# Latent attention: scores and maxima as products in two row tiles of 64, with the maximum subtracted by a product of its own

## The chip, the core and the metric

The kernel runs on one core of one Trainium2 chip. The metric is the device time of one execution in microseconds. Three runs of the kernel before gave 1570.2, 1570.38 and 1571.42 us; their median is 1570.38 us.

## The reference, cut to what matters

The program is four transformer layers over x of 16 rows (batch) by 56 tokens by 256 channels. Each layer has a cross attention to a context and a feed-forward part. Layers 1 and 2 use a latent attention: every batch row has its own context of 1500 keys of 64 numbers, rotated by position, and 16 heads of 64-number queries (896 query columns for 56 tokens) that have been folded with the weights. Per batch row the attention computes

```
s = q_h . k                    # 64 numbers deep, 896 queries x 1500 keys
w = exp(s - max over the keys of s)
o = (w . v) / (sum over the keys of w)      # v is 64 wide
```

The keys and queries are kept as a rounded part (fp32r, one pass on TensorE) and the rest, so that s = whole.whole + low.whole + whole.low.

## The kernel before, in words

Everything runs in `latent_attention` (line 1578), called for layers 1 and 2, and in the stage ahead of each (`queries_plain`, line 1229, for layer 1; `queries_roped`, line 1388, for layer 2), which also prepares batch row 0 through the class `LatentFirst` (line 936). Each engine has its own list of work, written out by hand; semaphores tie the lists together; a stage ends with a barrier of all engines.

Per batch row b, TensorE (`pe`) works through 12 score tiles of 125 keys (t = 0 to 11) in two halves of 6. A half is a stretch of 6 score tiles and then 6 `attend` steps that sum the weighted values. I call the first the score stretch. `scores` (L1739) makes one tile: for each half h of the 448 query columns a product with `kA` (whole keys in partitions 0-63, low keys in 64-127) and `qA` (whole queries, twice), and one with `kB` (whole keys, and ones in 32 of the other partitions) and `qB` (low queries, and the negated maxima in a mask), both 128 partitions deep. So the maximum is subtracted inside the second product. That is 4 products of 448 columns a tile, into two banks of `psS`; `psS` has two such pairs of banks, so tile t waits until ScalarE's exponential of tile t-2 is done (L1746). ScalarE takes one exponential of 125x896 per tile (L1815).

Between the score tiles TensorE also makes the products for the maxima of batch row b+1 (`score_for_max`, L1726): 21 products of 500 columns, 7 blocks of 128 queries by 3 thirds of the keys, with the table `AFTER` (L1587) saying how many follow each tile. Each lands in one of the three banks of `psW`, VectorE reduces it to a column of maxima (`maximum`, L1832), and the next product into that bank waits for that (L1731). After the first `attend` of the first half the output of row b-1 is turned on TensorE (`turn_output`), after the first `attend` of the second half the 7 columns of maxima are turned (`turn_maxima`) and VectorE spreads them over `qB` (`take_maxima`, L1847); the first score tile of the next row waits for that.

An `attend` (L1753) is 14 products in two column tiles (of 64 output partitions). The profile counts 28 matmuls, since an fp32 product is issued as two.

GpSimd rotates the keys of a pair of batch rows (`rope_keys`: three products L1081 and three sums L1086), the values of a row (`rope_rows`: L1104, L1109, L1113), and makes the low parts (`low_keys` L1096, `low_queries` L1697). SyncE moves whole and low keys and queries into `kA`, `kB`, `qA`, `qB` by DMA, and loads the columns of the context into `rawT`, of which there are two.

In the stage ahead of layer 1 GpSimd's list is `rope_keys(0)`, `low_keys(0)`, `fill` (which clears `kB`), `empty_queries`, `low_queries`, `rope_rows(0)`, `rope_keys(1)`. The maxima of row 0 are made in that stage for layer 1, and at the start of the attention, alone (`maxima_alone`), for layer 2.

## Time and profile before

| | before |
|---|---|
| median of three runs | 1570.38 us |
| span of the profiled execution, first to last instruction | 1566.5 us |
| TensorE matmuls busy | 1490.3 us (95%) |
| TensorE weight loads busy | 1208.7 us (77%) |
| VectorE busy | 886.1 us (57%) |
| ScalarE busy | 666.8 us (43%) |
| GpSimd busy | 641.9 us (41%) |
| mean granted TensorE clock | 0.988 of full speed |

The profiled execution has no time of its own beside its span; the runs' median is 3.9 us above the span, which is what lies around the first and the last instruction.

Read so: TensorE is busy nearly the whole span, yet a matmul's busy time in this profile runs past the start of the next one, so the pace is read from the distance between starts. The two latent attentions take from 161.6 to 580 us and from 835.6 to 1256 us of the span, a bit over half of it.

### The profile page before, as it was taken

The page shows a single profiled execution, that of the slowest core. Times are in us where ns is not written, and L with a number is a line of the kernel's source. Part 1 is how long each engine was busy: PE and PEld are TensorE (multiplying, and loading weights), DVE is VectorE, ACT ScalarE, POOL GpSimd, SP SyncE. Part 2 cuts the span into 40 slices and gives each one's busy share as a digit, 9 for nine tenths or more (in the row PEclk, how much of TensorE's full clock was granted, in tenths as well). Part 3 has the DMA queues.
Part 4 walks back from the last instruction along what each step waited for, and adds up shares of the span by engine and source line. Part 5 has one row for each costly group of instructions (what it writes and reads, how often), then busy time and mean ns, then how long its engine had stood idle before and what let it go on. Part 6 is the DMA issues. An engine that isn't in the chain of part 4 may idle for free. (4 is left out here: it accounts for less than half of the span.)

```text
span 1566.5 us, 39639 instructions
## 1 busy us (share of the span) xinstructions
PE 1490.3 (95%) x17164; PEld 1208.7 (77%) x17164; DVE 886.1 (57%) x1602; ACT 666.8 (43%) x973; POOL 641.9 (41%) x458
## 2 busy tenths in 40 slices
PE   7999999999999999889998999999999999898998
PEld 4684888888888877676666888888888878855566
DVE  6853656565656526876547555565656253477112
ACT  4544544444444433552013444544454424255221
POOL 1209565446544100635965644654462007221101
PEclk9999999999999999999999999999999999999999
DMA  7145654565454112214045546545632031082302
GB/s 170 80 109 119 152 137 106 124 136 128 106 127 100 39 51 78 90 65 121 1 88 126 128 114 139 113 101 111 142 71 65 3 93 32 1 304 81 105 21 67
DMA packets 67101, 154.47 MB, mean 99 GB/s; under 512 B 15228, under 2 KB 44476, under 8 KB 66192
## 3 DMA queue, kind: packets, MB, share of 16 engines
q1 hardware_dynamic: 66160, 150.10, 38.3%
q8 instruction: 136, 2.23, 0.6%
q0 software_dynamic: 768, 1.84, 0.4%
q14 instruction: 37, 0.30, 0.1%
HBM read 87.51 MB, written 5.51 MB: 59 GB/s over the span
## 5 line engine op out<-in xcount | busy, mean ns | idle before, releaser
L1815 ACT ACTIVATE latent_w<-latent_psS 125x896 f32<-125x896 f32 x384 | 352.0, 920 | 408.9 <-PE latent_psS L1750 405.7
L1836 DVE TENSOR_REDUCE latent_psW<-latent_psW 128x1 f32<-128x500 f32 x630 | 403.6, 682 | 216.1 <-PE latent_psW L1732 215.3
L1760 PEld LDWEIGHTS latent_psO<-latent_val,latent_w 125*64 125x64 f32 x10752 | 324.2, 138 | 26.5 <-issue 13.0
L1760 PE MATMUL latent_psO<-latent_val,latent_w 125*64 125x65 f32 x10752 | 340.2, 223 | 1.5 <-issue 1.5
L1749 PE MATMUL latent_psS<-latent_qA,latent_kA 128*125 128x448 f32 x768 | 289.5, 377 | 3.9 <-DVE latent_qB L1853 2.4
L1750 PE MATMUL latent_psS<-latent_qB,latent_kB 128*125 128x448 f32 x768 | 281.9, 367 | 0.0
L1732 PE MATMUL latent_psW<-latent_kA,latent_qA 128*128 128x500 f32 x642 | 206.3, 392 | 2.1 <-DVE latent_mx L1840 2.1
L1749 PEld LDWEIGHTS latent_psS<-latent_qA,latent_kA 128*125 128x125 f32 x768 | 142.8, 186 | 31.5 <-ACT latent_w L1815 4.6
L1750 PEld LDWEIGHTS latent_psS<-latent_qB,latent_kB 128*125 128x125 f32 x768 | 143.0, 186 | 19.9
L1732 PEld LDWEIGHTS latent_psW<-latent_kA,latent_qA 128*128 128x128 f32 x642 | 121.2, 189 | 14.7 <-DVE latent_mx L1840 3.6
L1081 POOL TENSOR_TENSOR latent_rawT<-latent_rawT,latent_ropeT 128x1000 f32<-128x1000 f32 x48 | 110.7, 2334 | 41.7 <-DVE all_xn L279 33.6
L1113 POOL TENSOR_TENSOR latent_val<-latent_raw,latent_turned_half 125x768 f32<-125x768 f32 x32 | 58.9, 1841 | 154.8 <-PE latent_psO L1760 152.7
L1697 POOL TENSOR_TENSOR latent_ql<-latent_q,latent_qh 128x448 fp32r<-128x448 f32 x30 | 34.2, 1141 | 159.4 <-ACT latent_qh L1806 159.2
L1547 DVE TENSOR_TENSOR q_u_roped<-q_ps_g,q_rope 128x448 f32<-128x448 f32 x96 | 53.2, 616 | 43.3 <-PE q_ps_g L1474 21.7
L1557 POOL TENSOR_TENSOR q_u_roped<-q_u_roped 128x448 f32<-128x448 f32 x48 | 54.2, 1156 | 53.4 <-DVE q_u_roped L1547 53.1
L1104 POOL TENSOR_TENSOR latent_turned_half<-latent_raw,latent_rope 125x384 f32<-125x384 f32 x64 | 63.4, 1012 | 24.3 <-DMA latent_raw<-in_ctx 24.2
L1858 DVE RECIPROCAL latent_rec<-latent_psO 128x7 f32<-128x7 f32 x32 | 6.6, 205 | 116.5 <-PE latent_psO L1760 116.5
L1096 POOL TENSOR_TENSOR latent_rawT<-latent_rawT,latent_high 128x1500 fp32r<-128x1500 f32 x16 | 54.1, 3384 | 20.2 <-ACT latent_high L1125 20.2
L1109 POOL TENSOR_TENSOR latent_raw<-latent_raw,latent_rope 125x768 f32<-125x768 f32 x32 | 59.1, 1847 | 2.4
L1086 POOL TENSOR_TENSOR latent_rawT<-latent_rawT 128x500 f32<-128x500 f32 x48 | 59.3, 1264 | 0.0
L1919 PE MATMUL out_ps<-latent_fold,latent_q 128*112 128x256 f32 x256 | 57.4, 380 | 1.8 <-PEq L1644 1.8
L1919 PEld LDWEIGHTS out_ps<-latent_fold,latent_q 128*112 128x112 f32 x256 | 44.3, 177 | 11.0 <-issue 2.0
(433 smaller groups left out, 2173.6 us busy)
## 6 DMA issues: line engine op xcount, KB each, us to landing
latent_qA<-latent_qh SPq DMA_DIRECT2D x128, 112.0 KB, 2.4
latent_rawT<-in_ctx_cols SPq DMA_DIRECT2D x32, 375.0 KB, 5.4
latent_rawT<-in_ctx_cols SPq DMA_DIRECT2D x64, 187.5 KB, 5.8
latent_raw<-in_ctx SPq DMA_DIRECT2D x32, 375.0 KB
latent_kA<-latent_high SPq DMA_DIRECT2D x32, 375.0 KB, 3.7
latent_kB<-latent_high SPq DMA_DIRECT2D x32, 375.0 KB, 5.3
latent_kA<-latent_rawT SPq DMA_DIRECT2D x32, 375.0 KB, 6.2
experts_wgu<-in_L_gu SPq DMA_DIRECT2D x8, 1024.0 KB, 15.6
```

The source lines that it names most:

```text
L1081: pool.tensor_tensor(x[:, :, at], x[:, :, at], self.ropeT[:, :, at], ALU.mult).then_inc(self.product, 1)
L1086: pool.tensor_tensor(x[:, 0, at], x[:, 0, at], x[:, 1, at], ALU.add).then_inc(self.keys_roped, 1)
L1104: last = pool.tensor_tensor(self.turned_half[:, :, lo:lo + 32], self.raw[b % 2][:, :, hi:hi + 32], self.rope[:, 1, :, lo:lo + 32], ALU.mult)
L1109: pool.tensor_tensor(self.raw[b % 2][:, :, :], self.raw[b % 2][:, :, :], self.rope[:, 0, :, :], ALU.mult).then_inc(self.roped, 1)
L1113: pool.tensor_tensor(self.val[b % 2][:, :, 0:DC], self.raw[b % 2][:, :, :], self.turned_half[:, :, :], ALU.add).then_inc(self.val_ready, 1)
L1732: pe.matmul((spare if alone and j % 2 else psW)[:, m, 0:THIRD], qA[u][:, j * 128:(j + 1) * 128], kA[u][:, n.part(m)], start=True, stop=Tru ...
L1749: pe.matmul(to[:, h, 0:GH], kA[u][:, at], qA[u][:, h * GH:(h + 1) * GH], start=True, stop=False)
L1750: last = pe.matmul(to[:, h, 0:GH], kB[u][:, at], qB[b % 2][:, h * GH:(h + 1) * GH], start=False, stop=True)
L1760: last = pe.matmul(sums[r:r + 64, c, :], w[t % ROUND][:, queries_of(c, r):queries_of(c, r) + 64], val[b % 2][:, t, :], start=(t == 0 and c ...
L1815: act.activation(w[t % ROUND][:, :].rearrange("p (h n) -> p h n", h=2), psS[0:KP, t % 2, :, 0:GH], ACT.Exp).then_inc(exp_done, 1)
L1836: dve.tensor_reduce(bank[:, THIRD + j:THIRD + j + 1], bank[:, 0:THIRD], mybir.AxisListType.X, ALU.max).then_inc(max_ready, 1)
L1919: last = pe.matmul(ps[0:TP, t % 2, 0:C], q[:, j, t * TP:(t + 1) * TP], fold[:, j, :], start=(j == 0), stop=(j == HP - 1))
```

## The change

Whole keys and low keys of a pair of batch rows now lie in `keys` buffers of 128 partitions and two copies, the second with the two rows swapped by DMA (`swap_rows`). So the keys of a batch row are there both in partitions 0-63 and in 64-127, and a product of 64 partitions can run in either half of TensorE's rows. The queries stay where they are: heads of the lower half of the partitions are multiplied in row tile 0, those of the upper half in row tile 1. `kA`, `kB`, `qA` and `qB` and their DMAs are gone; what is left of the query DMAs are two edges of 64x64.

A score tile is now 8 products of 64 partitions and 448 columns, in 4 pairs (one per row tile): whole.whole, which clears the banks; low.whole; whole.low; and a product of ones with `qM`, the masked maxima, which subtracts the maximum. Only this last pair waits for the maxima of the row (t = 0). A product for the maxima uses whole keys and whole queries alone, 64 deep, and alternates between the row tiles. `AFTER` has other numbers, two products for maxima have moved between the `attend` steps of the first half (`BETWEEN`), and the two turns come after the third `attend` (`TURN`). VectorE writes the masked maxima in two operations of 32x512 where it had one of 32x896. There is only one `rawT`, so the columns of the next pair load after the low keys have been made, and GpSimd's order is another one. The diff, cut to its core:

```diff
+    def store_edges(self, sp, b):
+
+        EDGE, GH, qh = self.EDGE, self.GH, self.qh[b % 3]
+        sp.wait_ge(self.qh_ready, b + 1)
+        for to, at, of, src in ((0, EDGE + GH, 64, EDGE), (64, 0, 0, GH)):
+            sp.dma_start(qh[to:to + 64, at:at + EDGE].bitcast(F32), qh[of:of + 64, src:src + EDGE].bitcast(F32)).then_inc(self.edges_came[b % 3], 16)
...
+    def of_row(self, which, b, r):
+
+        return self.home(which, b // 2)[64 * r:64 * r + 64, r ^ (b % 2), :]
+
+    def max_unit(self, x):
+
+        if x >= 18:
+            return x % 2, 3, x - 18
+        return x % 2, x // 6 + 4 * (x % 2), x // 2 % 3
+
+    def max_queries(self, b, r, j):
+
+        at = 128 * j + (self.EDGE if r == 0 else -3 * 128)
+        return self.qh[b % 3][64 * r:64 * r + 64, at:at + 128]
...
+    def swap_rows(self, sp, which, p, came):
+        keys = self.home(which, p)
+        for to, of in ((64, 0), (0, 64)):
+            sp.dma_start(keys[to:to + 64, 1, :].bitcast(F32), keys[of:of + 64, 0, :].bitcast(F32)).then_inc(came[p % 2], 16)
+
+    def store_whole(self, sp, p):
+        sp.wait_ge(self.whole_ready, p + 1)
+        self.swap_rows(sp, self.WHOLE, p, self.whole_came)
+
+    def store_low(self, sp, p):
+        sp.wait_ge(self.low_ready, p + 1)
+        self.swap_rows(sp, self.LOW, p, self.low_came)
...
+                first.load_mask(sp)
+                first.store_whole(sp, 0)
+                first.store_edges(sp, 0)
+                first.store_low(sp, 0)
                 first.load_columns(sp, 2)
                 first.load_columns(sp, 3)
-                first.load_mask(sp)
-                first.store_keys(sp, 0)
-                first.store_queries(sp, keys=False)
-                first.store_keys(sp, 1)
 
             @block.gpsimd
             def _(pool):
                 pool.wait_ge(norm.xn_ready, NT)
                 first.rope_keys(pool, 0)
+                first.fill(pool)
+                pool.wait_ge(rest.a_done, HP // 2)
+                first.empty_queries(pool, norm)
+                first.low_queries(pool, q, 0)
                 first.low_keys(pool, 0)
-                first.fill(pool)
-                first.empty_queries(pool, norm)
-                first.low_queries(pool, q)
                 first.rope_rows(pool, 0)
                 first.rope_keys(pool, 1)
 
...
-    AFTER = ((2, 2, 2, 2, 1, 1), (2, 2, 2, 2, 2, 1))
+    AFTER = ((2, 2, 2, 0, 2, 2), (2, 2, 0, 2, 0, 3))
+    BETWEEN = (2, 0)
+    TURN = 2
...
-                def score_for_max(b, x, alone=False):
-                    u, j, m = b % 3, x // 3, x % 3
+                def score_for_max(b, x):
+                    r, j, m = n.max_unit(x)
                     if x == 0:
-                        pe.wait_ge(n.kA_came[u], keys_here(b))
-                        pe.wait_ge(qA_came[u], 64 * set_turn(b))
-                    wait_from(pe, max_ready, b * NX + x - (5 if alone else 2))
-                    pe.matmul((spare if alone and j % 2 else psW)[:, m, 0:THIRD], qA[u][:, j * 128:(j + 1) * 128], kA[u][:, n.part(m)],
-                              start=True, stop=True).then_inc(max_scores, 1)
+                        n.whole_here(pe, b)
+                        pe.wait_ge(qh_ready, b + 1)
+                    if x == 18:
+                        n.edges_here(pe, b)
+                    wait_from(pe, max_ready, b * NX + x - 2)
+                    pe.matmul(psW[:, x % 3, 0:THIRD], n.max_queries(b, r, j), n.of_row(n.WHOLE, b, r)[:, n.part(m)],
+                              start=True, stop=True, tile_position=(64 * r, 0)).then_inc(max_scores, 1)
...
                 def scores(b, t):
-                    u = b % 3
                     if t == 0:
-                        pe.wait_ge(row_ready, b + 1)
-                        pe.wait_ge(n.kA_came[u], keys_here(b))
-                        pe.wait_ge(qB_came[b % 2], 32 * (b // 2) + 32)
-                    if t >= 2:
-                        pe.wait_ge(exp_done, b * KT + t - 1)
-                    to, at = psS[0:KP, t % 2, :, :], slice(t * KP, (t + 1) * KP)
-                    for h in range(2):
-                        pe.matmul(to[:, h, 0:GH], kA[u][:, at], qA[u][:, h * GH:(h + 1) * GH], start=True, stop=False)
-                        last = pe.matmul(to[:, h, 0:GH], kB[u][:, at], qB[b % 2][:, h * GH:(h + 1) * GH], start=False, stop=True)
+                        n.keys_here(pe, b)
+                        pe.wait_ge(qh_ready, b + 1)
+                        pe.wait_ge(ql_ready, b + 1)
+                    wait_from(pe, exp_done, b * KT + t - 1)
+                    at = slice(t * KP, (t + 1) * KP)
+                    rows = lambda v, r: v[64 * r:64 * r + 64]
+                    to = lambda r: psS[0:KP, t % 2, r, 0:GH]
+                    for r in range(2):
+                        pe.matmul(to(r), n.of_row(n.WHOLE, b, r)[:, at], rows(n.own(b), r), start=True, stop=False,
+                                  tile_position=(64 * r, 0), skip_group_check=True)
+                    for r in range(2):
+                        pe.matmul(to(r), n.of_row(n.LOW, b, r)[:, at], rows(n.own(b), r), start=False, stop=False,
+                                  tile_position=(64 * r, 0), skip_group_check=True)
+                    for r in range(2):
+                        pe.matmul(to(r), n.of_row(n.WHOLE, b, r)[:, at], rows(ql[b % 2], r), start=False, stop=False,
+                                  tile_position=(64 * r, 0), skip_group_check=True)
+                    if t == 0:
+                        pe.wait_ge(row_ready, 2 * b + 2)
+                    for r in range(2):
+                        last = pe.matmul(to(r), rows(n.ones, r)[:, 0:KP], rows(qM[b % 2], r)[:, n.EDGE * r:n.EDGE * r + GH], start=False, stop=True,
+                                         tile_position=(64 * r, 0), skip_group_check=True)
                     last.then_inc(scores_done, 1)
...
-                            if i == 0 and half == 0 and b:
+                            if i == TURN and half == 0:
+                                if b:
+                                    if ahead:
+                                        pe.wait_ge(max_ready, (b + 1) * NX + x)
+                                    turn_output(b - 1)
+                                    turned_at = x
                                 if ahead:
-                                    pe.wait_ge(max_ready, (b + 1) * NX + x)
-                                turn_output(b - 1)
-                            if i == 0 and half == 1 and ahead:
+                                    x = some_maxima(x, BETWEEN[half])
+                            if i == TURN and half == 1 and ahead:
                                 turn_maxima(b + 1)
                 turn_output(B - 1)
...
                 def maximum(b, x):
-                    j, m = x // 3, x % 3
-                    bank = psW[:, m, :]
+                    r, j, m = n.max_unit(x)
                     dve.wait_ge(max_scores, b * NX + x + 1)
-                    dve.tensor_reduce(bank[:, THIRD + j:THIRD + j + 1], bank[:, 0:THIRD], mybir.AxisListType.X, ALU.max).then_inc(max_ready, 1)
-
-                def maxima_alone(j):
...
-                    dve.tensor_tensor(qB[b % 2][64:64 + MAX_ROWS, :].rearrange("p (c n) -> p c n", n=128),
-                                      psW[0:MAX_ROWS, 0, 0:128].unsqueeze(1).to_broadcast([MAX_ROWS, QTL, 128]), mask[:, :, :], ALU.mult).then_inc(row_ready, 1)
+                    for r in range(2):
+                        dve.tensor_tensor(qM[b % 2][64 * r:64 * r + MAX_ROWS, :].rearrange("p (c n) -> p c n", n=128),
+                                          psW[0:MAX_ROWS, 0, 0:128].unsqueeze(1).to_broadcast([MAX_ROWS, 4, 128]),
+                                          mask[:, r, :].rearrange("p (c n) -> p c n", n=128), ALU.mult).then_inc(row_ready, 1)
```

TensorE, the first half of a batch row (layer 1, row 1) in the kernel before. `psS` are the score banks, `psW` the banks for maxima and turns, `psO` the sums of the attention; xN is the count of products in a row.

```order
L1750 MATMUL latent_psS<-latent_qB_1383,latent_kB_51_1374 125x448
L1732 MATMUL latent_psW<-latent_kA_50_1373,latent_qA_70_1872 128x500 x2
L1749 MATMUL latent_psS<-latent_qA_60_1384,latent_kA_49_1372 125x448
L1750 MATMUL latent_psS<-latent_qB_1383,latent_kB_51_1374 125x448
L1749 MATMUL latent_psS<-latent_qA_60_1384,latent_kA_49_1372 125x448
L1750 MATMUL latent_psS<-latent_qB_1383,latent_kB_51_1374 125x448
L1732 MATMUL latent_psW<-latent_kA_50_1373,latent_qA_70_1872 128x500 x2
```

The same place in the changed kernel: one score tile with the pair for maxima ahead of it and behind it.

```order
L1731 MATMUL latent_psW<-latent_keys_59_1383,latent_qh_66_1860 128x500 x2
L1759 MATMUL latent_psS<-latent_qh_65_1859,latent_keys_49_1372 125x448 x2
L1762 MATMUL latent_psS<-latent_qh_65_1859,latent_keys_50_1373 125x448 x2
L1765 MATMUL latent_psS<-latent_ql_67_1861,latent_keys_49_1372 125x448 x2
L1770 MATMUL latent_psS<-latent_qM_68_1862,latent_ones_1376 125x448 x2
L1731 MATMUL latent_psW<-latent_keys_59_1383,latent_qh_66_1860 128x500 x2
```

Four products of a score tile have become eight; the two for maxima are two as before. Further on, TensorE from the last pair of maxima of the first score stretch to the end of its `attend` steps, changed kernel:

```order
L1731 MATMUL latent_psW<-latent_keys_59_1383,latent_qh_66_1860 128x500 x2
L1781 MATMUL latent_psO<-latent_val_64_1858,latent_w_1863 64x65 x14
L1781 MATMUL latent_psO<-latent_val_64_1858,latent_w_1864 64x65 x14
L1781 MATMUL latent_psO<-latent_val_64_1858,latent_w_69_1865 64x65 x14
L1789 MATMUL latent_psW<-all_ident,latent_osb_1871 128x128 x3
L1791 MATMUL latent_psW<-all_ident,latent_osb_1871 64x64 x2
L1731 MATMUL latent_psW<-latent_keys_59_1383,latent_qh_66_1860 128x500 x2
L1781 MATMUL latent_psO<-latent_val_64_1858,latent_w_70_1866 64x65 x14
```

Before, the turn stood after the first of these steps and no product for maxima stood among them. GpSimd in the stage ahead of layer 1, kernel before, from the low keys of the first pair to the values of row 0 (`rope_keys(1)` follows):

```order
L1096 TENSOR_TENSOR latent_rawT_33_1077<-latent_rawT_33_1077,latent_high_1376 128x1500
L1067 MEMSET latent_val_57_1380 125x12
L1070 MEMSET latent_kB_51_1374 64x1500
L1070 MEMSET latent_kB_52_1375 64x1500
L1073 MEMSET latent_kB_51_1374 32x1500
L1073 MEMSET latent_kB_52_1375 32x1500
L995 MEMSET latent_mx_1379 128x64
L997 MEMSET latent_qB_1383 64x896
L1005 TENSOR_TENSOR latent_ql_55_1378<-latent_q,latent_qh_61_1385 128x448
L1104 TENSOR_TENSOR latent_turned_half_1377<-latent_raw_35_1079,latent_rope_1078 125x12x32 x2
L1109 TENSOR_TENSOR latent_raw_35_1079<-latent_raw_35_1079,latent_rope_1078 125x768
L1113 TENSOR_TENSOR latent_val_57_1380<-latent_raw_35_1079,latent_turned_half_1377 125x12x64
```

The same in the changed kernel:

```order
L1110 TENSOR_TENSOR latent_rawT_1077<-latent_rawT_1077 128x500 x3
L1095 MEMSET latent_val_55_1378 125x12
L1097 MEMSET latent_ones_1376 128x128
L998 MEMSET latent_mx_1377 128x64
L1000 MEMSET latent_qM_60_1384 128x512
L1012 TENSOR_TENSOR latent_ql_52_1375<-latent_q,latent_qh_1381 128x448
L1120 TENSOR_TENSOR latent_keys_50_1373<-latent_rawT_1077,latent_keys_49_1372 128x1500
L1129 TENSOR_TENSOR latent_turned_half_1374<-latent_raw_35_1079,latent_rope_1078 125x12x32 x2
L1134 TENSOR_TENSOR latent_raw_35_1079<-latent_raw_35_1079,latent_rope_1078 125x768
L1138 TENSOR_TENSOR latent_val_55_1378<-latent_raw_35_1079,latent_turned_half_1374 125x12x64
L1105 TENSOR_TENSOR latent_rawT_1077<-latent_rawT_1077,latent_ropeT_1076 128x2x500 x3
L1110 TENSOR_TENSOR latent_rawT_1077<-latent_rawT_1077 128x500 x3
```

The low keys (128x1500) have moved from ahead of the low queries to behind them, and the last two rows now work in the same `rawT` as the first.

## Rows read from the trace of the kernel before

**Rows 1.** The page's costliest groups: out<-in xcount | busy us, mean ns | idle before.
```profile
L1836 DVE TENSOR_REDUCE latent_psW<-latent_psW 128x1 f32<-128x500 f32 x630 | 403.6, 682 | 216.1 <-PE latent_psW L1732 215.3
L1760 PE MATMUL latent_psO<-latent_val,latent_w 125*64 125x65 f32 x10752 | 340.2, 223 | 1.5 <-issue 1.5
L1749 PE MATMUL latent_psS<-latent_qA,latent_kA 128*125 128x448 f32 x768 | 289.5, 377 | 3.9 <-DVE latent_qB L1853 2.4
```

**Rows 2.** Busy by stretch: us; PE, PEld, DVE, ACT, POOL; clock; DMA share; GB/s.
```profile
995.92:1022.13 26.21, 26.18 (x417) 23.32 (x413) 15.55 (x25) 12.04 (x14) 11.21 (x9) 1.00 0.71 157
1022.13:1029.46 7.33, 7.33 (x38) 6.24 (x34) 6.55 (x11) 4.72 (x6) 1.85 (x1) 1.00 0.48 120
1009.04:1016.62 7.58, 7.58 (x39) 6.43 (x36) 6.23 (x10) 4.72 (x6) 2.04 (x2) 1.00 1.00 217
1231.96:1237.97 6.01, 5.64 (x28) 4.05 (x24) 0.83 (x2) 4.19 (x5) 0.00 (x0) 1.00 0.00 1
```

**Rows 3.** Timeline of one score tile with maxima: start us, us, engine, line, operation.
```profile
1010.41 0.37 PE L1749 MATMUL latent_psS<-latent_qA,latent_kA 128*125 128x448 f32 x1
1010.42 0.18 PEld L1750 LDWEIGHTS latent_psS<-latent_qB,latent_kB 128*125 128x125 f32 x1
...
1011.02 0.37 PE L1750 MATMUL latent_psS<-latent_qB,latent_kB 128*125 128x448 f32 x1
...
1011.23 0.61 PE L1732 MATMUL latent_psW<-latent_kA,latent_qA 128*128 128x500 f32 x2
1011.43 0.92 ACT L1815 ACTIVATE latent_w<-latent_psS 125x896 f32<-125x896 f32 x1 [0.34 <-PE latent_psS L1750]
...
1011.68 0.36 PE L1749 MATMUL latent_psS<-latent_qA,latent_kA 128*125 128x448 f32 x1
```

**Rows 4.** Timeline of the last batch row of layer 2, which has no maxima to make.
```profile
1234.05 0.47 PE L1749 MATMUL latent_psS<-latent_qA,latent_kA 128*125 128x448 f32 x1 [0.19 <-ACT latent_w L1815]
...
1236.14 0.47 PE L1749 MATMUL latent_psS<-latent_qA,latent_kA 128*125 128x448 f32 x1 [0.18 <-ACT latent_w L1815]
```

**Rows 5.** Timeline of layer 0's scores, in tiles of 64x64 (two row, two column tiles).
```profile
46.14 0.66 PE L583 MATMUL xattn_ps_a<-latent_q,xattn_qT 64*64 64x256 f32 x8
46.62 0.61 PE L583 MATMUL xattn_ps_a<-xattn_keys,xattn_qT 64*64 64x256 f32 x8
47.16 1.13 PE L571 MATMUL xattn_ps_y<-xattn_w__1_49,xattn_w__2_50 128*128 128x256 f32 x4
```

**Rows 6.** Weight loads of 112 columns in a row, layer 1's feed-forward.
```profile
640.54 1.04 PEld L2147 LDWEIGHTS ffn_ps_y<-ffn_w__83_8836,ffn_hT 128*112 128x112 f32 x9 [0.89 <-issue]
```

**Rows 7.** Timeline where TensorE goes from attend steps to scores, and back to attend.
```profile
1009.04 0.47 PE L1749 MATMUL latent_psS<-latent_qA,latent_kA 128*125 128x448 f32 x1
...
1009.35 0.37 PE L1750 MATMUL latent_psS<-latent_qB,latent_kB 128*125 128x448 f32 x1
...
1016.30 0.39 PE L1732 MATMUL latent_psW<-latent_kA,latent_qA 128*128 128x500 f32 x1
...
1016.62 1.04 PE L1760 MATMUL latent_psO<-latent_val,latent_w 125*64 125x65 f32 x28
...
1017.68 0.09 PEld L1737 LDWEIGHTS latent_psW<-all_ident,latent_mx 128*32 128x32 f32 x1 [0.17 <-DVE latent_mx L1844]
```

**Rows 8.** GpSimd at the end of the stage ahead of layer 1.
```profile
129.16 3.36 POOL L1096 TENSOR_TENSOR latent_rawT<-latent_rawT,latent_high 128x1500 fp32r<-128x1500 f32 x1 [1.56 <-ACT latent_high L1125]
...
139.16 1.14 POOL L1005 TENSOR_TENSOR latent_ql<-latent_q,latent_qh 128x448 fp32r<-128x448 f32 x1
...
145.95 6.86 POOL L1081 TENSOR_TENSOR latent_rawT<-latent_rawT,latent_ropeT 128x1000 f32<-128x1000 f32 x3
...
152.78 3.64 POOL L1086 TENSOR_TENSOR latent_rawT<-latent_rawT 128x500 f32<-128x500 f32 x3
```

**Rows 9.** Context columns at the start of layer 2: six DMAs issued, GpSimd's first use.
```profile
821.88 3.31 SPq L1044 DMA_DIRECT2D latent_rawT<-in_ctx_cols  x6
...
832.00 6.83 POOL L1081 TENSOR_TENSOR latent_rawT<-latent_rawT,latent_ropeT 128x1000 f32<-128x1000 f32 x3 [8.12 <-DMA latent_rawT<-in_ctx_cols]
```

327 lines of the change are left out of this document (148 added, 179 removed).

## The prediction

> **What bounds the kernel now.** The page's costliest groups come first [rows 1]. The reader sees that TensorE's attend steps (L1760) and scores (L1749; L1750 is alike) have next to no idle time ahead of them, while VectorE's reductions have 216.1 us of it, nearly all spent waiting for the products for the maxima. So TensorE carries the end, and a change counts by what it does to TensorE's time per batch row.
>
> The windows of layer 2 come second [rows 2]. A batch row is 26.21 us, with TensorE busy throughout. Its score stretches are 7.33 us (10 products for maxima) and 7.58 us (11). Without maxima a stretch takes 6.01 us and TensorE has idle time in it. The other 11.3 us of a row are attend steps and turns.
>
> Third, the timeline of one score tile, read by starts, because a matmul's busy time runs past the next start [rows 3]. From 1010.41 to 1011.23 stand four products of 448 columns: 0.82/4 = 0.205 us each (0.203 where rows are rounded the other way). The two of 500 columns take 1011.68 − 1011.23 = 0.45, so 0.225 each. A stretch with 11 is 24 x 0.203 + 11 x 0.225 = 7.35, and 0.2 more at its two edges, where TensorE changes the shape of its tiles: 0.31 from the first to the second score product instead of 0.203, and 0.32 from the last product for maxima to the first attend instead of 0.225 [rows 7].
>
> VectorE needs 403.6/630 = 0.64 us a reduction [rows 1], 13.5 us in the 26.2 of a row, but 7.0 in a stretch of 7.58: it is the next bound there. Then ScalarE: last product of a tile at 1011.02, exponential at 1011.43, 0.92 us long [rows 3], and without maxima two tiles are 1236.14 − 1234.05 = 2.09 us, 1.045 a tile [rows 4].
>
> **What a pair costs.** A tile was 4 products, 0.81 us. It is now 8 in 4 pairs. From above a pair is two products, 0.406; from below one, 0.203. The row nearest to it is L583's, in tiles of 64x64: 16 records of 256 columns start between 46.14 and 47.16, 0.064 us apart, where L571's four of the same width and type but full size take 1.13 us, at most 0.28 each [rows 5]. That is about a quarter each, so four tiles ran side by side almost fully. I take 0.203 a pair of scores and 0.225 a pair of maxima. The scores then cost what they did, and the gain is in the maxima.
>
> Weight loads go from 4 a tile to 8. A load of 125 columns starts at 1010.42, 0.01 behind a product that occupies the same rows [rows 3], so loads lie beside products; L583's loads kept its pace of 0.064 too. For them I take nothing. The bound above: nine loads of 112 columns come at most 0.107 apart ((1.04 − 0.18)/8, the last one's 0.18 taken off) [rows 6], about 0.12 for 125 columns. If two tiles' loads cannot lie beside each other, a pair needs 0.24.
>
> The Trainium skill, "TensorE: Matmul & The Clock Gate", section "The mechanism", holds that a weight load runs beside a product in flight only where their row groups differ. The load at 1010.42 speaks against it here. By that rule every pair of this change would pay its load, which is the exposed-load case among the rivals. The next section, "Measured speedup vs the span model", has 3.07 for four row tiles; an estimate from it, with half of that loss on a pair, is 0.203 x 1.15 = 0.233, which would leave the kernel where it is. No row of this case has a pair of this length.
>
> **The stretches.** Bare: 24 x 0.203 + 5 x 0.225 + 0.21 at the edges = 6.21 us. Three things hold them up. A tile with no maxima behind it (0.81) waits until the exponentials' 1.045, 0.23 each: one tile in the first half (t = 3), two in the second (t = 2 and 4). A tile with a pair behind it is 0.81 + 0.225 = 1.04, while its two reductions need 1.28; three banks let two such tiles pass and hold up the third by 0.24, once in the first half. And t = 0 of the row waits in its last pair for the spread maxima or the exponential before it, 0.2. So 6.21 + 0.23 + 0.24 + 0.2 = 6.88 and 6.21 + 0.46 = 6.67, 13.55 against 14.91: −1.36 us a row (bounds: 0 where the waits take it all, −2.5 bare).
>
> `BETWEEN` puts one pair of maxima among the attend steps: 0.225, the two changes of shape 0.1 + 0.1 [rows 7], and 0.07 for the gap to the first full-length product: +0.50 (0.23 to 0.7). The turn of the maxima had VectorE to wait for, 0.17 in the row shown [rows 7]; behind the third attend it has not: −0.15 (0 to −0.3). The output's turn had no such wait.
>
> Per row −1.36 + 0.50 − 0.15 = −1.01 us. Thirty rows make maxima; the last of each layer does not, and there a stretch stays at 6.01. So −30 us. GpSimd and VectorE are busy 11.2 and 15.6 us of a row [rows 2] and stay under 25; the columns of the next pair load later, behind its low keys, but have a pair's 50 us.
>
> **The stage ahead of layer 1.** Before, GpSimd ends `rope_keys(1)` at 152.78 + 3.64 = 156.42, and the attention follows at once. Now its columns can load only when the low keys of pair 0 are made, in the same `rawT`, and these stand behind the low queries, which end at 139.16 + 1.14 = 140.3 [rows 8]; the queries, not GpSimd, set that time, so the removed `memset`s give nothing. Low keys until 140.3 + 3.36 = 143.7, SyncE's two low swaps and their issue about 1 us, then the six column DMAs. At the start of layer 2 six take 832.00 − 821.88 = 10.1 us from their first issue to GpSimd's first use [rows 9]. So 154.8; `rope_rows` is done by then. Then 6.86 + 3.64 = 10.5 [rows 8]: 165.3, against 156.42, +9. With instant DMAs it would be 149.2 + 10.5 = 159.7 (`rope_rows` takes the 5.5 us that lie between 140.3 and 145.95), +3.3; with more traffic +11. I take +8. In layer 2 that rotation lies inside the attention. The rest (fewer DMAs, only one pair waiting for `row_ready`): −1.
>
> **Sum.** The profiled span of 1566.5 and 3.9 around it are 1570.4, the median. 1570.4 − 30 + 8 − 1 = 1547.4, so 1547; its own range 1533 to 1562 (0.5 to 1.5 a row, the stage +3 to +11).
>
> **Rivals.**
>
> *Dear pairs (slower).* Loads of the two tiles don't lie beside each other: 0.24 a score pair, +0.037 on 48 pairs, of which the waits above absorb about half, +0.9 to 1.0 a row. The gain per row is gone and the stage's 7 stay: 1577. It decides from 0.235 a pair on, where rows and stage cancel. With exposed loads (0.203 + 0.12) the 48 pairs add 5.8 less waits of 1.1: +4.6 − 1.0 a row, 1690. For: TensorE's load queue is busy 23.3 of 26.2 us already [rows 2] and gets twice the loads. Against: rows 5.
>
> *No overlap (slower).* Products of 448 columns in two row tiles run one behind the other: 24 x 0.203 more a stretch, +9.7 a row over 32 rows: about 1880. Against: rows 5.
>
> *No change.* A pair of about 0.23, or waits for banks and exponentials that take all the maxima give: 1568 to 1573.
>
> *It doesn't do what it says.* If only the last pair's waiting for maxima and not the pairs work as said (0.203 for a pair of scores, but the maxima in series), 10 x 0.225 a row are not won: −1.0 + 2.2 − waits of 1.1 is about 0, again no change.
>
> *A bigger gain.* Waits of only 0.15 a stretch: 0.8 more a row, 1523. For: 1.045 a tile allows 6.2 us. Against: the reductions come in bursts.
>
> **Chances.** A measurement here can tell 0.2% from no change, 1567.2 to 1573.5. The forecast 0.59, the bigger gain 0.11, no change 0.10 (with what doesn't do what it says), dear pairs 0.15, no overlap 0.05. So faster 0.70, same 0.10, slower 0.20. The range goes from 1528, with 0.07 below it, to 1580, with 0.12 above it (exposed loads and no overlap, and the far half of the dear pairs).
>
> **What would show it.** Starts of L1759, L1762, L1765 and L1770 0.2 us apart from pair to pair (0.24: dear; 0.4: none side by side) and a pair of L1731 of 0.225; score stretches of 6.9 and 6.7 us, a third pair of maxima that waits for VectorE; a row of 25.2 us; GpSimd's `rope_keys(1)` ahead of layer 1 idle for a DMA until about 155, and the attention 8 us later. I am wrong if a pair is over 0.23, if the stretches stay above 7.2 waiting for banks, or if the end of that stage stays where it was.

## The result

| | before | changed |
|---|---|---|
| median | 1570.9 us (4 runs) | 1562.62 us (4 runs, 1559.81 to 1563.1) |
| span of the profiled execution | 1566.5 us | 1561.0 us |
| mean granted TensorE clock | 0.988 | 0.979 |

The ratio is 0.9941, with an interval from 0.9926 to 0.9956: faster by 8 us, about 0.6%, where I had forecast 23.

The changed kernel's page has these costliest groups, in the columns of [rows 1]:

```profile
L1859 DVE TENSOR_REDUCE latent_parts<-latent_psW 128x1 f32<-128x500 f32 x630 | 386.1, 672 | 245.6 <-PE latent_psW L1731 245.6
L1781 PE MATMUL latent_psO<-latent_val,latent_w 125*64 125x65 f32 x10752 | 342.7, 223 | 7.2 <-issue 7.2
L1759 PE MATMUL latent_psS<-latent_qh,latent_keys 64*125 64x448 f32 x768 | 187.8, 422 | 1.5 <-ACT latent_w L1838 1.5
```

VectorE still waits for TensorE, more than before (245.6 us against 216.1). Larger, too, is the time that TensorE stands idle ahead of attend products and for which the profile names no engine and no transfer ("issue"): 7.2 us against 1.5 [rows 1].

The windows of the changed kernel, in the columns of [rows 2]: a batch row of layer 2, its two score stretches, the output's turn with the pair of maxima behind it, a long row of layer 1 and the row after it.

```profile
1022.34:1047.71 25.37, 25.37 (x462) 21.84 (x461) 15.23 (x26) 11.81 (x14) 17.40 (x11) 1.00 0.53 125
1024.94:1031.82 6.88, 6.88 (x63) 5.43 (x59) 5.60 (x10) 4.81 (x6) 4.43 (x3) 1.00 1.00 218
1038.19:1044.90 6.71, 6.71 (x62) 5.50 (x58) 3.82 (x7) 4.71 (x6) 6.71 (x4) 1.00 0.20 74
1034.42:1035.59 1.17, 1.17 (x13) 0.69 (x10) 0.00 (x0) 0.31 (x1) 0.00 (x0) 1.00 0.94 183
...
248.75:278.34 29.59, 27.19 (x463) 22.98 (x465) 16.57 (x28) 12.01 (x14) 19.55 (x14) 0.94 0.43 101
278.34:303.69 25.35, 25.35 (x463) 21.76 (x465) 16.50 (x28) 13.14 (x15) 7.87 (x6) 1.00 0.22 57
```

So the row went from 26.21 to 25.37 us and the stretches from 7.33 and 7.58 to 6.88 and 6.71, as forecast. What was not forecast is a row of 29.59 us between rows of 25.4.

The timeline of the changed kernel shows the pairs, two products to a row (x2), in the columns of [rows 3]:

```profile
1026.08 0.37 PE L1759 MATMUL latent_psS<-latent_qh,latent_keys 64*125 64x448 f32 x2
...
1026.28 0.36 PE L1762 MATMUL latent_psS<-latent_qh,latent_keys 64*125 64x448 f32 x2
...
1026.48 0.37 PE L1765 MATMUL latent_psS<-latent_ql,latent_keys 64*125 64x448 f32 x2
...
1026.69 0.37 PE L1770 MATMUL latent_psS<-latent_qM,latent_ones 64*125 64x448 f32 x2
...
1026.89 0.61 PE L1731 MATMUL latent_psW<-latent_keys,latent_qh 64*128 64x500 f32 x2
```

A pair starts 0.203 us behind the one ahead of it, the time of one product.

Where the time went, by the starts of VectorE's masked maxima (one a row, so 15 intervals in a layer) in the two profiled executions and in four of the experiments:

| us | first row of layer 1 | 15 intervals, layer 1 | between | 15 intervals, layer 2 | rest |
|---|---|---|---|---|---|
| before | 160.6 | 390.9 | 283.1 | 393.3 | 338.7 |
| changed | 173.1 | 388.8 | 282.4 | 381.4 | 335.2 |
| rotation inside | 161.7 | 389.7 | 284.0 | 381.1 | 339.2 |
| loads apart | 168.7 | 380.3 | 282.4 | 379.6 | 337.5 |
| both | 158.9 | 379.2 | 283.9 | 379.5 | 337.4 |
| both, none between | 158.0 | 379.7 | 284.0 | 376.8 | 336.5 |

Layer 2 gave 11.9 us. Layer 1 should have given the same and gave 2.1, and its start came 12.5 us late. These two are the questions for the experiments. "Between" and "rest" are mostly code that the edits do not touch; "between" also holds the last row of layer 1 and the start of layer 2's attention.

### The profile page after: what moved, and what is told of

It is laid out like the page before. It is cut to its first block and busy times, and to the rows that moved or that the text cites. A ratio compares the mean times of both kernels' runs of the same rounds, so it can differ in the third digit from the quotient of the medians.

```text
span 1561.0 us, 42633 instructions
## 1 busy us (share of the span) xinstructions
PE 1470.3 (94%) x18688; PEld 1162.8 (74%) x18700; DVE 876.5 (56%) x1634; ACT 659.2 (42%) x973; POOL 624.0 (40%) x448
## 3 DMA queue, kind: packets, MB, share of 16 engines
HBM read 87.54 MB, written 5.51 MB: 60 GB/s over the span
## 5 line engine op out<-in xcount | busy, mean ns | idle before, releaser
L1859 DVE TENSOR_REDUCE latent_parts<-latent_psW 128x1 f32<-128x500 f32 x630 | 386.1, 672 | 245.6 <-PE latent_psW L1731 245.6
L1781 PEld LDWEIGHTS latent_psO<-latent_val,latent_w 125*64 125x64 f32 x10752 | 324.8, 138 | 37.3 <-issue 23.5
L1781 PE MATMUL latent_psO<-latent_val,latent_w 125*64 125x65 f32 x10752 | 342.7, 223 | 7.2 <-issue 7.2
L1759 PE MATMUL latent_psS<-latent_qh,latent_keys 64*125 64x448 f32 x768 | 187.8, 422 | 1.5 <-ACT latent_w L1838 1.5
L1105 POOL TENSOR_TENSOR latent_rawT<-latent_rawT,latent_ropeT 128x1000 f32<-128x1000 f32 x48 | 110.5, 2329 | 143.7 <-DMA latent_rawT<-in_ctx_cols 110.0
L1770 PE MATMUL latent_psS<-latent_qM,latent_ones 64*125 64x448 f32 x768 | 162.5, 365 | 0.2
L1765 PE MATMUL latent_psS<-latent_ql,latent_keys 64*125 64x448 f32 x768 | 162.0, 365 | 0.0
L1762 PE MATMUL latent_psS<-latent_qh,latent_keys 64*125 64x448 f32 x768 | 161.9, 366 | 0.0
L1731 PE MATMUL latent_psW<-latent_keys,latent_qh 64*128 64x500 f32 x630 | 156.0, 416 | 1.5 <-issue 1.5
L1759 PEld LDWEIGHTS latent_psS<-latent_qh,latent_keys 64*125 64x125 f32 x768 | 79.9, 183 | 42.7 <-ACT latent_w L1838 30.6
L1731 PEld LDWEIGHTS latent_psW<-latent_keys,latent_qh 64*128 64x128 f32 x630 | 85.2, 186 | 24.1 <-DVE latent_parts L1859 7.0
L1770 PEld LDWEIGHTS latent_psS<-latent_qM,latent_ones 64*125 64x125 f32 x768 | 89.7, 184 | 7.2 <-DVE latent_qM L1876 1.4
L1765 PEld LDWEIGHTS latent_psS<-latent_ql,latent_keys 64*125 64x125 f32 x768 | 89.6, 184 | 6.1
L1762 PEld LDWEIGHTS latent_psS<-latent_qh,latent_keys 64*125 64x125 f32 x768 | 89.9, 185 | 2.9
L1876 DVE TENSOR_TENSOR latent_qM<-latent_psW,latent_mask 32x512 fp32r<-32x512 f32 x64 | 43.5, 680 | 33.9 <-PE latent_psW L1747 32.9
```

The source lines that it names most:

```text
L1105: pool.tensor_tensor(x[:, :, at], x[:, :, at], self.ropeT[:, :, at], ALU.mult).then_inc(self.product, 1)
L1731: pe.matmul(psW[:, x % 3, 0:THIRD], n.max_queries(b, r, j), n.of_row(n.WHOLE, b, r)[:, n.part(m)], start=True, stop=True, tile_position=(6 ...
L1759: pe.matmul(to(r), n.of_row(n.WHOLE, b, r)[:, at], rows(n.own(b), r), start=True, stop=False, tile_position=(64 * r, 0), skip_group_check= ...
L1762: pe.matmul(to(r), n.of_row(n.LOW, b, r)[:, at], rows(n.own(b), r), start=False, stop=False, tile_position=(64 * r, 0), skip_group_check=True)
L1765: pe.matmul(to(r), n.of_row(n.WHOLE, b, r)[:, at], rows(ql[b % 2], r), start=False, stop=False, tile_position=(64 * r, 0), skip_group_chec ...
L1770: last = pe.matmul(to(r), rows(n.ones, r)[:, 0:KP], rows(qM[b % 2], r)[:, n.EDGE * r:n.EDGE * r + GH], start=False, stop=True, tile_positi ...
```

## The experiments

Kernels whose result is given with a ratio and an interval ran four times, the others once. Experiments on single terms are therefore read from the rows of their traces more than from their total time.

### The late start of layer 1

GpSimd at the end of the stage ahead of layer 1, changed kernel (timeline, columns as in [rows 8], which is the same place before):

```profile
141.80 1.13 POOL L1012 TENSOR_TENSOR latent_ql<-latent_q,latent_qh 128x448 fp32r<-128x448 f32 x1 [10.20 <-ACT latent_qh L1008]
142.89 3.44 POOL L1120 TENSOR_TENSOR latent_keys<-latent_rawT,latent_keys 128x1500 fp32r<-128x1500 f32 x1
...
147.50 4.96 SPq L1057 DMA_DIRECT2D latent_rawT<-in_ctx_cols  x6
...
159.20 6.78 POOL L1105 TENSOR_TENSOR latent_rawT<-latent_rawT,latent_ropeT 128x1000 f32<-128x1000 f32 x3 [7.14 <-DMA latent_rawT<-in_ctx_cols]
165.94 3.62 POOL L1110 TENSOR_TENSOR latent_rawT<-latent_rawT 128x500 f32<-128x500 f32 x3
...
169.91 2.90 PE L220 MATMUL latent_psO<-all_ident 128*128 128x128 f32 x12 [13.14 <-PEq L1271]
```

The low keys end at 146.3, GpSimd first uses the columns 11.7 us after the first issue of their loads, the rotation ends at 169.6, and TensorE has stood still for 13.1 us. The first experiment takes that rotation out of the stage:

```diff
                 first.rope_rows(pool, 0)
-                first.rope_keys(pool, 1)
...
-                if not n.maxima_made:
-                    n.rope_keys(pool, 1)
+                n.rope_keys(pool, 1)
```

> The rotation of the second pair's keys (rope_keys(1)) moves from the stage ahead of layer 1 into the attention of layer 1, as layer 2 has it; the loads of its columns stay where they are. Theory (the stage lost its 9.6 us to that rotation's late columns): the attention starts at about 160.5 us of the span instead of 169.9, when VectorE's last maxima are there, and the kernel takes 1553 us (1562.6 - 9.5). GpSimd then rotates until about 172, in time for the whole keys in the middle of row 0. Rival (the start only moves the wait: row 0 or row 1 then waits for the rotated keys): the first score stretch of row 1 or its maxima wait, and the time stays at 1559 to 1563.

Measured: 1555.12 us, ratio to the kernel before 0.9894 (0.9859 to 0.9929). The attention's first operation comes at 159.21 us instead of 169.88, and no row waits for the rotated keys. In the span 11.4 us were won up to the first row, and 6 of them were given back in parts that the edit does not touch ("between" 284.0 against 282.4, "rest" 339.2 against 335.2, and longer idle times in layer 1). So the cause of the late start is shown; the whole came out at 7.5 us, 2 short of the expectation, and its four runs lie far apart (1549.54 to 1557.87 us).

### The long rows of layer 1

The changed kernel's rows 1, 3, 7 and 9 of layer 1 take 27.3, 29.6, 27.1 and 28.1 us. Timeline of TensorE in rows 1, 3 and 9; three attend steps are 84 records.

```profile
209.23 2.37 PE L1781 MATMUL latent_psO<-latent_val,latent_w 125*64 125x65 f32 x73
213.23 0.57 PE L1781 MATMUL latent_psO<-latent_val,latent_w 125*64 125x65 f32 x11 [1.64 <-issue]
...
261.93 1.32 PE L1781 MATMUL latent_psO<-latent_val,latent_w 125*64 125x65 f32 x37
265.64 1.96 PE L1781 MATMUL latent_psO<-latent_val,latent_w 125*64 125x65 f32 x47 [2.40 <-issue]
...
420.07 1.90 PE L1781 MATMUL latent_psO<-latent_val,latent_w 125*64 125x65 f32 x57
424.43 1.03 PE L1781 MATMUL latent_psO<-latent_val,latent_w 125*64 125x65 f32 x27 [2.45 <-issue]
```

A step is 28 records and has waits ahead of its first only. The idle times stand behind records 73, 37 and 57, which is inside a step (56 + 17, 28 + 9, 56 + 1): no semaphore of the program is waited for there. Each falls at the end of a time in which the DMA engines were full: keys, six column loads and the values' load, 2.6 MB, follow each other on SyncE's queue. The loads were pulled apart:

```diff
                             n.load_columns(sp, 2 * p + 2)
+                            wait_from(sp, scores_done, b * KT + ROUND)
                             n.load_columns(sp, 2 * p + 3)
```

> In both attentions the column loads of a pair's second row are issued only when the row's first six score tiles are done, so that the burst of 2.6 MB on SyncE's queue becomes two smaller ones. Theory (TensorE's idle times of 1.6 to 2.5 us in attend steps of layer 1, of which nothing but issue is shown as the end, are its instructions waiting behind the burst): the idle times before L1781 in layer 1 go from 6.5 us to under 2, the four long rows (27.1 to 29.6 us) become 25.4 to 26, and the kernel gains 5 to 10 us: 1553 to 1558. Rival (they have nothing to do with the loads): the idle times stay as they are, and the time stays at 1562.

Measured: 1549.6 us, ratio 0.987 (0.984 to 0.9899). TensorE's idle time ahead of L1781 in layer 1 is 1.1 us, the four rows take 25.7, 25.9, 25.5 and 26.5, and the layer's 15 intervals 380.3 instead of 388.8. That is 8.5 us by the edit. Another 4.4 us were won ahead of layer 1, in code that is the same (below), so the gain in total time overstates the edit.

The next kernel leaves out part of the loads: from the third pair on, `load_columns` makes only the first of its three DMAs.

> From the third pair on, only one of the three column loads of a batch row is made (the kernel leaves out the second plane of the keys' rotation): 0.75 MB instead of 1.5 MB in each burst, with everything else unchanged. Theory (instructions wait behind the burst): the idle times of TensorE for issue in layer 1 get much shorter or go, the rows of layer 1 from the fourth on take 25.4 us, time 1553 to 1556. Rival (no link to the loads): rows of 27 to 29.6 us stay, 1562.

Measured: 1552.73 us. No such idle time is left, and every row of layer 1 from row 1 on takes 25.35 to 25.42 us. With less to load the idle times go. How much less is enough depends on the kernel: with another table they are back although the loads are apart (further down).

Is the burst enough by itself? In the kernel before, the column loads were moved up behind the keys:

```diff
                         n.store_keys(sp, b + 2)
+                        if b % 2 == 0 and b // 2 + 2 < NPAIR:
+                            n.load_columns(sp, b + 4)
+                            n.load_columns(sp, b + 5)
                         n.load_rows(sp, b + 2)
                         store_queries(b + 2)
-                    if b % 2 == 0 and b // 2 + 2 < NPAIR:
-                        n.load_columns(sp, b + 4)
-                        n.load_columns(sp, b + 5)
```

> The kernel before, with one thing moved on SyncE's queue: in every even row the six column loads follow the keys at once and stand ahead of the values' load and the queries, so that 3.0 MB are issued in one burst, where the kernel before has full queues for 6 us at a time. Theory (TensorE's instructions wait behind a burst of full queues; it needs neither row tiles nor more instructions): rows with idle times for issue of 1 to 3 us appear in this kernel too, four or more of them, and it takes 1575 to 1585 us. Rival (the idle times need the changed kernel's longer list of TensorE instructions): no such idle time, 1570 to 1572.

Measured: 1591.54 us, ratio 1.0142 (1.0125 to 1.0159), outside what was expected and mostly for another reason. The loss is in one early row of each layer (36.5 and 34.9 us). In layer 1 its idle time stands ahead of a product for the maxima and not within a step:

```profile
196.67 1.17 PE L1732 MATMUL latent_psW<-latent_kA,latent_qA 128*128 128x500 f32 x2 [7.60 <-issue]
```

That product waits in the program for the next row's keys and queries, which now stand on the queue with and behind the columns; the profile shows that wait as "issue" too. Layer 2 has such a wait as well (4.15 us), and ahead of it one within an attend step. The kernel before has a smaller one at the same place, in a row of 27.8 us between rows of 26.2; the first line is from this experiment, the second from the kernel before:

```profile
879.48 0.57 PE L1760 MATMUL latent_psO<-latent_val,latent_w 125*64 125x65 f32 x11 [2.74 <-issue]
864.29 0.57 PE L1760 MATMUL latent_psO<-latent_val,latent_w 125*64 125x65 f32 x11 [1.27 <-issue]
```

Another one, of 1.30 us at 395.95 us, makes the one later row of layer 1 that is long (27.75). So the idle times within a step need neither row tiles nor the longer list, but this kernel has two and not the four or more expected. All other later rows stay at 26.2 to 26.4 although their DMA engines are full for 14 us at a time. The windows of two such bursts in this kernel (the last three columns: clock, DMA share, GB/s):

```profile
227.00:241.00 14.00, 14.00 (x215) 12.51 (x214) 7.30 (x13) 7.33 (x9) 4.92 (x4) 1.00 1.00 217
280.00:294.00 14.00, 14.00 (x215) 12.50 (x214) 7.30 (x12) 7.00 (x10) 4.51 (x3) 1.00 0.97 209
```

and in the changed kernel, up to the idle times in rows 1 and 3:

```profile
200.00:211.00 11.00, 11.00 (x201) 9.12 (x199) 7.23 (x12) 6.20 (x8) 3.08 (x2) 1.00 0.99 221
253.00:263.00 10.00, 10.00 (x173) 8.12 (x170) 6.59 (x12) 5.86 (x8) 2.80 (x2) 1.00 1.01 225
```

TensorE is busy through 14 us of full DMA engines in the one and stops after 10 or 11 in the other. So full DMA engines alone do not stop TensorE; my theory needed its second half, that TensorE is just then at the end of a block of its instructions. The last experiment tests that by shifting TensorE's list and nothing else:

```diff
-                keep_busy(pe, g, psO[:, 0:128], 6)
+                keep_busy(pe, g, psO[:, 0:128], 26)
```

> The changed kernel with 20 more small products (40 records of TensorE) at the start of each attention, ahead of its first row; nothing else is touched. In the changed kernel TensorE stood idle in the third attend step but behind 73, 37 and 57 of the 84 records of three attend steps (rows 1, 3 and 9 of layer 1). Theory (TensorE waits for its own instructions, which come in blocks at fixed places of its list): with 40 records more ahead, the same idle times stand 40 records earlier in the program: behind record 33 and 17 of the 84 in rows 1 and 9, and in row 3 ahead of the attend steps, among the turn or the scores; time 1562 + 4 to 6 us. Rival (TensorE waits for data or a bank): the idle times stay behind the same records, or vanish.

Measured: 1574.47 us. Timeline of TensorE in rows 1 and 7 of layer 1:

```profile
212.98 1.21 PE L1781 MATMUL latent_psO<-latent_val,latent_w 125*64 125x65 f32 x33
216.71 2.98 PE L1781 MATMUL latent_psO<-latent_val,latent_w 125*64 125x65 f32 x51 [2.53 <-issue]
...
371.52 1.79 PE L1781 MATMUL latent_psO<-latent_val,latent_w 125*64 125x65 f32 x53
376.21 1.15 PE L1781 MATMUL latent_psO<-latent_val,latent_w 125*64 125x65 f32 x31 [2.90 <-issue]
```

In row 1 the idle time stands behind record 33 instead of 73, exactly the 40 that were put ahead. In row 7 of the changed kernel it stood behind eight score records after the 84, behind record 92, and here it is behind 53, 39 earlier. In rows 3 and 9 it is gone, and row 5 has a new one. With the rotation inside, where the whole attention runs 11 us earlier, the idle times stand behind 73, 37 and 57, as in the changed kernel. So they hang on places in TensorE's list and on the burst. The time expected (4 to 6 us more) was too small by half; layer 2 has new idle times too (384.1 us instead of 381.4).

That TensorE waits there for its next instructions can be seen in the traces themselves. Their DMA queues have one called "instruction", with packets of 16 KB. Its lines in the pages (packets, MB, share of 16 engines) of the changed kernel and of the kernel before:

```profile
q8 instruction: 149, 2.44, 0.7%
q8 instruction: 136, 2.23, 0.6%
```

The traces have 38,119 and 34,904 records of TensorE's list, counted over products, weight loads and waits; 149 x 256 is 38,144 and 136 x 256 is 34,816. So a packet is 256 instructions of TensorE's list. The idle times of the changed kernel in layer 1 stand behind 3516, 5308, 9147 and 10940 of these records, those of the shifted one behind 3516, 7356 and 9148. Counted from 3516, these are 7, 22 and 29 times 256, and 15 and 22 times 256, to within one record: all of them stand at the ends of blocks of 256.

The packets come too late there. During the burst ahead of row 1's idle time, 204 to 208 us holds none, and 210 to 212 us the next one:

```profile
q1 hardware_dynamic: 198, 0.87, 100.7%
...
q1 hardware_dynamic: 185, 0.27, 65.6%
q8 instruction: 1, 0.02, 4.3%
```

| us | packet ahead starts | next packet, start to end | TensorE idle |
|---|---|---|---|
| changed, row 1 | 197.9 | 210.6 to 212.0 | 211.6 to 213.2 |
| changed, row 3 | 249.2 | 262.8 to 264.1 | 263.2 to 265.6 |
| changed, row 7 | 357.5 | 370.1 to 371.4 | 371.2 to 372.7 |
| changed, row 9 | 408.1 | 421.8 to 423.1 | 422.0 to 424.4 |
| shifted, row 1 | 200.0 | 214.0 to 215.4 | 214.2 to 216.7 |
| loads apart, row 9 | 396.9 | 408.9 to 410.2 | 410.6 to 411.5 |
| before, layer 2, row 1 | 848.5 | 861.4 to 862.8 | 863.0 to 864.3 |

Each time TensorE goes on 1.2 to 1.6 us after the packet has landed. It is the packet's start that is late, 11 to 15 us behind the one ahead of it; its own time is about 1.3 us. The wait for keys of 7.60 us, by contrast, ends 7 us after the last packet and at no block's end. In the burst of the kernel before with the columns moved up, two packets start 14.4 us apart (224.5 and 238.9), yet the second lands when TensorE still has a fifth of its block to go, and nothing stops.

Both repairs together:

> Both repairs together: the second pair's keys are rotated inside the attention of layer 1, and the column loads of a pair's second row wait for the middle of the row. Theory (the two losses are separate: the late start of layer 1's attention, and TensorE's instructions behind the burst): the gains add up, 1562.6 - 9.6 - 10 = 1541 to 1545, attention of layer 1 from about 160 us, every row of it 25.4 to 26.5. Rival (they share a cause, the time in which columns come): the time stays near the 1549.6 us of the loads apart alone.

Measured: 1541.99 us, ratio 0.9816 (0.98 to 0.9833). The losses were separate: against the loads apart alone, the rotation inside brings 9.8 us up to the first row of layer 1 and 1.1 us in its rows.

### The terms of a row

In the next kernel the score products of both halves work in row tile 0 on the same partitions, so it computes the second half of the heads from the first.

> All eight products of a score tile work in row tile 0, on the operands of partitions 0 to 63 (so the second half of the heads gets the first half's scores, and its maxima); their number, columns and banks stay. Theory (the two products of a pair run side by side in different row tiles): each product then takes 0.203 us of its own, a score tile 1.62 us, a row 25.4 + 12 x 0.81 less the waits that go (0.8) = 34.3 us, the kernel 1562.6 + 32 x 9 = about 1850 us. Rival (the pace of 0.2 us a pair comes from somewhere else): little change.

Measured: 1829.99 us, a row of 33.99. Its timeline has each two products in a row, 0.40 us apart:

```profile
1051.41 0.56 PE L1762 MATMUL latent_psS<-latent_qh,latent_keys 64*125 64x448 f32 x2
1051.81 0.56 PE L1765 MATMUL latent_psS<-latent_ql,latent_keys 64*125 64x448 f32 x2
1052.21 0.57 PE L1770 MATMUL latent_psS<-latent_qM,latent_ones 64*125 64x448 f32 x2
```

The pair of two row tiles does run side by side, at no price that can be seen.

> Only the products for the maxima are taken out of the row tiles: all 21 of a row work in row tile 0 (on the first heads' queries, so the kernel subtracts other maxima than those of its rows); the score pairs stay. Theory of the prediction (the gain lies in the maxima, the score pairs cost what four full products did): ten pairs become twenty products, +10 x 0.225 = 2.25 us a row, of which the waits of 0.24 + 0.23 + 0.46 absorb up to 0.9, so a row of 26.7 to 27.3 us instead of 25.4. Rival (stretches are set by VectorE and ScalarE, not by the products): a row of 25.4 to 25.8 us.

Measured: 1588.63 us, a row of 26.50 us, 1.13 more than the changed kernel's. The ten pairs are worth 2.25 us bare and 1.13 in place. It is more than the rival allowed and just below the theory's 26.7: waits take half of what the maxima give. It also shows that the change without them, with the same tables and turns, would be slower than the kernel before, whose row is 26.21.

The pair of products for maxima between the attend steps, moved into the second stretch:

```diff
-    AFTER = ((2, 2, 2, 0, 2, 2), (2, 2, 0, 2, 0, 3))
-    BETWEEN = (2, 0)
+    AFTER = ((2, 2, 2, 0, 2, 2), (2, 2, 2, 2, 0, 3))
+    BETWEEN = (0, 0)
```

> No product for maxima stands among the attend steps (BETWEEN = (0, 0)); its pair stands behind the fourth score tile of the second half instead, AFTER = ((2,2,2,0,2,2), (2,2,2,2,0,3)). Theory (a pair among attend steps costs 0.5 us, two changes of shape and itself; in a stretch 0.225, half of it in a wait that goes, and up to 0.25 for VectorE's banks): a row of 25.37 - 0.5 + 0.25 to 0.5 = 25.1 to 25.4 us. Rival (the burst of maxima in the second stretch costs more in waits for VectorE than the two changes of shape): a row over 25.4.

Measured: a row of 25.15 us (1555.93 us in all, with idle times of 1.3 to 3.2 us in four rows of layer 1). The second stretch goes from 6.71 to 7.09 and the attend part from 11.78 to 11.18.

For the turns, `TURN = 2` became 0:

> Both turns, and the pair of maxima with the first, go back behind the first attend step (TURN = 0). Theory of the prediction (the later turn saves the 0.17 us wait for VectorE ahead of the turn of the maxima, and nothing at the output's turn): a row of 25.5 to 25.6 us instead of 25.37. Rival: TensorE now waits for the reductions of the stretch's last products, ahead of the output's turn and of the pair behind it: 26 us or more.

Measured: 1590.54 us, a row of 26.80, 1.43 more; the rival was right. The timeline shows TensorE and its weight load waiting for VectorE ahead of both turns:

```profile
1062.14 0.28 PE L1747 MATMUL latent_psW<-all_ident,latent_mx 128*32 128x128 f32 x1 [0.97 <-DVE latent_mx L1867]
...
1074.82 0.55 PE L1789 MATMUL latent_psW<-all_ident,latent_osb 128*128 128x128 f32 x3 [0.32 <-DVE latent_parts L1859]
```

The place of the turns is what makes tables with two or three products at the end of a stretch possible.

Then the table with no products between the attend steps, together with both repairs:

> Both repairs (second pair's keys rotated inside the attention, column loads of the second row apart) and no pair of maxima among the attend steps, AFTER = ((2,2,2,0,2,2), (2,2,2,2,0,3)). Theory: the row of 25.15 us seen with that table in the changed kernel comes here too, 30 x 0.23 = 7 us less than the 1542.0 of both repairs alone: 1534 to 1536. Rival (the burst of reductions eats it once nothing else waits): 1540 to 1542.

Measured: 1536.43 us, ratio 0.9801 (0.9773 to 0.9829), the fastest of all kernels here by its median, about 2% below the kernel before. Three of its runs took 1535.35 to 1536.96 us and one, with a mean granted clock of 0.957, 1544.07. Its undisturbed rows are 25.15 us, but rows 1, 7 and 9 of layer 1 take 26.8, 25.8 and 27.0: idle times of 1.40, 0.54 and 1.57 us are back at the ends of blocks, with the loads apart.

```profile
197.22 0.51 PE L1780 MATMUL latent_psO<-latent_val,latent_w 125*64 125x65 f32 x9 [1.40 <-issue]
```

So layer 1 gains nothing (379.7 us against 379.2), layer 2 gains 2.7, and the 7 us expected became 5.6. Spreading the loads makes the packets less late; it does not keep them on time.

> The same two repairs with AFTER = ((2,2,0,2,2,3), (2,2,0,2,2,2)) and none between: 11 products in the first half, 10 in the second, and the tile without maxima is the third in both. Theory (a tile without maxima behind two with them gives VectorE its time back before the third pair): no waits of 0.24 to 0.33 us for VectorE's banks, a row of 24.8 to 25.1 us, 1524 to 1534. Rival (such a tile waits for the exponentials just as long, and the three at the end of the first half hold up the output's turn): 25.15 us a row or more.

Measured: 1548.87 us, a row of 25.56: the theory fell. The half with 11 products took 7.46 us and the one with 10 took 6.89. A tile without maxima in third place did not save the later pairs from waiting. Layer 1 has four idle times at ends of blocks here, 0.7 to 1.3 us.

## Why the prediction was wrong

The direction was right and the size was not: −8 us for −23, at the very edge of its own range of 1533 to 1562. (The bounds named with that range, all taken together, give 1527 to 1565.) By its own steps:

- **A pair costs one product**: right. 0.203 us between pairs, and 33.99 us a row without them. With it fall the dear pairs and the case without overlap. The Trainium skill, "TensorE: Matmul & The Clock Gate", section "The mechanism", says that a weight load overlaps with products in flight only where the row groups differ, by which every pair would pay for its loads; the pairs of this kernel start 0.203 us apart and show no such price. The same section also lets a load run ahead when it goes to the background weight buffer, and with that the trace agrees.
- **The stretches**: 6.88 and 6.67 forecast, 6.88 and 6.71 measured. That the first fits to 0.01 is in part luck: the 0.2 us at t = 0 is not in the timeline, the tiles t = 2 and 3 take 0.36 us more than bare instead of 0.47, and the last two tiles wait 0.12 and 0.20 us that the sum did not have.
- **A pair between attend steps**: +0.50 forecast, and 1.17 us for turn and pair together against 0.64 us for the turn alone before (1004.22 to 1004.86) measured, +0.53. The table without it is better by 0.22 us a row.
- **The turns**: −0.15 forecast as a difference to before; the second half's attend part, where only the maxima's turn has moved, went from 5.51 to 5.41 us. What I missed is what the move carries: 1.43 us a row under the new table.
- **The row**: −1.01 forecast, −0.84 measured in undisturbed rows, so −25 us instead of −30 for thirty rows.
- **The step that failed: every row of both layers gets the row's gain.** The sum multiplied one undisturbed row of layer 2 by thirty. Rows 1, 3, 7 and 9 of layer 1 lost 10.6 us together (1.9 + 4.2 + 1.8 + 2.7 above 25.37). TensorE stood idle for 8.0 us of it (1.64 + 2.40 + 1.50 + 2.45), because its instructions came late in the burst of loads that the single `rawT` brings. Another 1.8 us are the granted clock, which fell to its lower level (1.2 of 2.4 GHz) for a part of row 3, behind the idle time: 0.73 on average from 264 to 270 us, and 0.94 over the 29.6 us of the row. The prediction said that the columns "have a pair's 50 us" and looked only at when they must arrive, not at what else they hold up.
- **The stage ahead of layer 1**: mechanism right, +8 taken and +12.5 measured at the first row. About 4 us of that are the granted clock and not the change: in the five kernels (loads apart, one row tile, maxima in one tile, none between, turns first) that have the same stage and a clock of 1.00 from 40 to 80 us, the first row comes at 168.6 to 169.2 us, +8.0 to +8.6 to the kernel before, whose clock was 0.98 there. The late rotation alone is worth 9.8 us, by the loads apart with and without it. That its end was forecast at 165.3 and comes at 165.1 in the kernel with the loads apart is luck: the low keys were ready at 141.8 us instead of 143.7, and the columns took 11.75 us instead of the 10.1 of [rows 9].
- **The remainder** (mostly code not touched) came out 4.2 us shorter, by which the miss is smaller than its parts.

Of the rivals, none named this. "No change: waits in the stretches eat what the maxima give" (1568 to 1573) came nearer in size and had the wrong place.

One thing stays open. The part ahead of layer 1, in which TensorE's list is the same in all kernels built on the change, ran under a mean granted clock of 0.90 from 40 to 80 us in the changed kernel and of 1.00 in the one with the loads apart, and the first copy of the queries came at 130.0 and 125.5 us. Whether this belongs to the kernel or to the run is not shown. The four runs of the changed kernel lie close together (1559.81 to 1563.1 us), but those of the kernel with the rotation inside spread over 8 us, with mean clocks of 0.978 to 0.983, and each kernel has one trace.

```profile
40.00:80.00 40.00, 35.72 (x425) 24.12 (x429) 32.88 (x57) 22.43 (x46) 9.50 (x5) 0.90 0.16 67
```

This is the window of the changed kernel; the same window of the kernel with the loads apart:

```profile
40.00:80.00 40.00, 35.67 (x452) 25.54 (x450) 34.60 (x64) 22.56 (x48) 9.07 (x5) 1.00 0.14 58
```

## What to carry to other kernels

A gain read in one undisturbed row is a rate and not a sum: before multiplying it, ask which rows run beside something that the change has moved, here a burst of loads. When a buffer is taken away, follow its loads: to whom they come late (the stage, 9.8 us), and beside what they now run (the instructions of the busiest engine, 10.6 us with the clock). And compare kernels by the parts that the edit touches; the untouched parts of these kernels differ by up to 4 us from one to another, which is half of the effect measured here. When an engine stops and the profile says only "issue", look at the instruction queue in the list of DMA queues.
